# Projecting queries and keys as rows by tokens, rotated between two blocks of 128 rows

## The edit

The columns of the query and key weights are put in another order: the first block of 128 holds the first 8 numbers of each head, the second the last 8. Weights become the stationary side, so each product gives 128 rows by 512 tokens, rows being numbers of heads. The rotation then works between two blocks, and the transposes of queries and keys are gone. Their bias is added by ScalarE instead of VectorE. The products for the values share the first bank of the up product; queries and keys have two banks. The parts are stored by 12 transfers a chunk instead of one, into the same rows of DRAM as before. The rope table is laid out as rows by tokens. Cut where lines are only renamed, or where what is removed can be seen in the kernel above:

```diff
+    rope_sb = sb("rope_sb", [P, 2, CH])
+    qk = sb("qk", [P, BLOCKS, CH])
...
-    qk_bank = f.banks[:, 6, :]
-    v_bank = f.banks[:, 7, 0:D]
+    qk_banks = [f.banks[:, 6 + k, :] for k in range(2)]
+    v_bank = f.up[0][:, 0:D]
...
             def store_parts(j):
-                sp.wait_ge(part2_s, (j + 1) * TT)
-                dst = qk_dram[bass.ds(j // QC, 1), :, bass.ds((j % QC) * CH, CH)]
-                sp.dma_start(dst.rearrange("b (m p) t -> p (b m) t", p=P),
-                             parts[:, :, :, :].rearrange("p c m t -> p (c m) t")).then_inc(parts_out_s, 16)
+
+                sp.wait_ge(part2_s, (j + 1) * BLOCKS)
+                rows = qk_dram[bass.ds(j // QC, 1), :, bass.ds((j % QC) * CH, CH)].rearrange(
+                    "b (c w h f i) t -> c w f (b h) i t", c=PARTS, w=2, f=PAIR, i=HALF)
+                for c in range(PARTS):
+                    for which in range(2):
+                        for half in range(PAIR):
+                            sp.dma_start(rows[c, which, half], parts[:, c, which * PAIR + half, :]).then_inc(parts_out_s, 16)
...
                 if back:
-                    wait(sp, roped_s, (i - 1) * TT)
-                    sp.dma_start(rope_sb[:, :, :, :], rope[bass.ds((i - 1) * CH, CH), :].rearrange(
-                        "(t p) (a d) -> p t a d", p=P, a=2)).then_inc(rope_loaded_s, 16)
+                    wait(sp, roped_s, (i - 1) * BLOCKS)
+                    sp.dma_start(rope_sb[:, :, :], rope[:, :, bass.ds(((i - 1) % QC) * CH, CH)].rearrange(
+                        "a p t -> p a t")).then_inc(rope_loaded_s, 16)
                 if late:
                     store_parts(i - 2)
...
+            def rope_pair(j, which):
+
+                n = j * BLOCKS + which * PAIR
+                low, high = (qk[:, which * PAIR + half, :] for half in range(PAIR))
+                sin = rope_sb[:, 1, :]
+                pool.wait_ge(qk_biased_s, n + 2)
+                if which == 0:
                     pool.wait_ge(rope_loaded_s, (j + 1) * 16)
                 wait(pool, roped_s, n)
...
+                pool.tensor_tensor(qk_sin[:, 0, :], high, sin, ALU.mult).then_inc(rope_step_s, 1)
+                pool.tensor_tensor(qk_sin[:, 1, :], low, sin, ALU.mult).then_inc(rope_step_s, 1)
+                for half, op in ((0, ALU.subtract), (1, ALU.add)):
+                    pool.wait_ge(rope_step_s, n + half + 1)
+                    pool.wait_ge(cos_s, n + half + 1)
+                    wait(pool, rest_s, n + half + 1 - BLOCKS)
+                    pool.tensor_tensor(qk_rot[:, which * PAIR + half, :], qk_cos[:, half, :], qk_sin[:, half, :],
+                                       op).then_inc(roped_s, 1)
+
+            def second_part_late(j, m):
+
+                pool.wait_ge(rest_s, j * BLOCKS + m + 1)
+                pool.tensor_tensor(parts[:, 1, m, :], rest[:, m % 2, :],
+                                   w.consts[:, 3, 0:1].to_broadcast([P, CH]), ALU.mult).then_inc(part1_late_s, 1)
...
+            def last_part(j, m):
+
+                if m < 2:
+                    pool.wait_ge(part1_s, j * 2 + m + 1)
                 else:
...
+                    pool.wait_ge(part1_late_s, j * 2 + m - 1)
+                if m == 0:
+                    wait(pool, parts_out_s, j * PIECES)
+                pool.tensor_tensor(parts[:, 2, m, :], rest[:, m % 2, :], parts[:, 1, m, :],
+                                   ALU.subtract).then_inc(part2_s, 1)
...
+                    for m in (2, 3):
+                        second_part_late(i - 2, m)
+                        last_part(i - 2, m)
                 if ahead:
                     norm_root(pool, f, f.ln1, i + 1)
                 if back:
...
+                    rope_pair(i - 1, 0)
+                    for m in (0, 1):
+                        last_part(i - 1, m)
+                    rope_pair(i - 1, 1)
                 if front:
                     norm_root(pool, f, ln2, i)
...
+            def qk_block(j, m):
+
+                n = j * BLOCKS + m
+                if m == 0:
                     pe.wait_ge(x2_hi_s, (j + 1) * KD)
                     pe.wait_ge(x2_lo_s, (j + 1) * KD)
...
+                wait(pe, qk_biased_s, n - 1)
+                product(pe, qk_banks[m % 2], lambda c, k: wqkv_sb[c][:, k, m * P:(m + 1) * P],
+                        lambda c, k: x2nT[c][:, k, :], KD).then_inc(qk_s, 1)
+
+            def v_tile(j, t, front):
+
+                if t == 0 and front:
+                    pe.wait_ge(f.h_s, (j + 1) * FB + FB - 1)
+                wait(pe, v_biased_s, j * TT + t)
+                product(pe, v_bank, lambda c, k: x2nT[c][:, k, t * P:(t + 1) * P],
+                        lambda c, k: wqkv_sb[c][:, k, 2 * D:3 * D], KD).then_inc(v_s, 1)
 
...
             def step(i, front=False, back=False, late=False, ahead=False, load=False):
                 j = i - 1
                 split(i, 0, W1)
+                if front and late:
+                    pe.wait_ge(v_biased_s, j * TT)
                 for b in range(FB):
                     if front:
                         pe_up(pe, f, i, b)
                     if front and b == 0:
-                        if late:
-                            pe.wait_ge(rest_s, (j - 1) * TT + 2)
                         pe_turn_logits(pe, f, i)
                     if front and b == 1:
                         pe.wait_ge(f.top_s, (i + 1) * TT)
-                    if late and b < 2:
-                        turn_tile(j - 1, TT - 2 + b, False, i)
                     if back and b == 4:
-                        wait(pe, rest_s, j * TT)
                         pe.wait_ge(ln2.normed_s, (j + 1) * TT)
                         transpose_tokens(pe, f, x2n).then_inc(x2_t_s, 1)
                 split(i, 0, W2)
...
                     if t == 2 and ahead:
                         turn_ahead(i, back)
                     if back:
-                        qkv_tile(j, t)
-                    if back and t >= 2:
-                        turn_tile(j, t - 2, ahead, i)
+                        for m in ((0, 1), (2,), (3,), ())[t]:
+                            qk_block(j, m)
+                        v_tile(j, t, front)
                     if front and t == 3 and ahead:
                         pe_logits(pe, f, i + 1)
...
+            act.wait_ge(biases_s, 5 * 16)
+
+            def add_bias(j, m):
+                n = j * BLOCKS + m
+                act.wait_ge(qk_s, n + 1)
+                wait(act, roped_s, (j - 1) * BLOCKS + (m // PAIR + 1) * PAIR)
+                act.activation(qk[:, m, :], qk_banks[m % 2], ACT.Identity, bias=bqk_sb[:, m:m + 1]).then_inc(qk_biased_s, 1)
+
+            def first_part(j, m):
+                act.wait_ge(roped_s, j * BLOCKS + m + 1)
+                if m == 0:
+                    wait(act, parts_out_s, j * PIECES)
+                act.activation(parts[:, 0, m, :], qk_rot[:, m, :], ACT.Copy).then_inc(part0_s, 1)
+
+            def second_part(j, m):
+                act.wait_ge(rest_s, j * BLOCKS + m + 1)
+                act.activation(parts[:, 1, m, :], rest[:, m % 2, :], ACT.Copy).then_inc(part1_s, 1)
 
...
             def step(i, front=False, back=False, late=False, ahead=False, load=False):
                 j = i - 1
...
                     if front:
                         act_gelu(act, f, i, b)
                     if late and b < 2:
-                        first_part(j - 1, TT - 2 + b)
+                        first_part(j - 1, 2 + b)
                     if back and b == 4:
                         act.wait_ge(x2_t_s, j + 1)
-                        wait(act, qkv_s, j * TT)
+                        wait(act, qk_s, j * BLOCKS)
+                        wait(act, v_s, j * TT)
                         for k in range(KD):
                             take_hi(act, f, x2nT, k, x2_hi_s)
                 if front:
                     act_router_exp(act, f, i)
+                if back:
+                    add_bias(j, 0)
+                    add_bias(j, 1)
+                    first_part(j, 0)
+                    add_bias(j, 2)
+                    first_part(j, 1)
+                    second_part(j, 0)
                 if ahead:
                     act.wait_ge(f.xn_t_s, i + 2)
                     for k in range(KD):
                         take_hi(act, f, f.xnT, k, f.xn_hi_s)
                 if back:
-                    first_part(j, 0)
-                    second_part(j, 0)
-                    first_part(j, 1)
+                    add_bias(j, 3)
+                    second_part(j, 1)
                 if ahead:
                     act_take_logits(act, f, i + 1)
                     act_fetch_gelu(act, f)
...
                 if isinstance(i, int) and i == 0:
                     act_split(act, WQKV)
                     act_split(act, WO)
-                if back:
-                    second_part(j, 1)
             run(act, step)
 
         @block.vector
         def _(dve):
...
+            def v_bias(j, t):
```

(125 more changed lines are left out.)

## The program it belongs to

```python
x = x + 0.5 * ffn(layernorm(x))
x = x + attn(layernorm(x))
x = x + 0.5 * ffn(layernorm(x))

def attn(x):
    q, k, v = (split_heads(x @ W.T + b) for W, b in ((Wq, bq), (Wk, bk), (Wv, bv)))
    q, k = (u * cos + rotate_half(u) * sin for u in (q, k))   # rotate_half: (-second 8, first 8)
    return join_heads(softmax(q @ k.T * 0.25) @ v) @ Wo.T + bo

def ffn(x):
    gate = sum of the two largest of softmax(x @ router), made to sum to one
    return (gelu(x @ w1 + b1) @ w2 + b2) * gate
```

## Where the time went without the edit

| | |
|---|---|
| time, median of 3 runs | 3940.71 us (3938.62 to 4403.09) |
| profiled execution, its own time | 3938.45 us |
| its span | 3936.5 us |
| PE busy over the span | 3817.8 us (97%) |
| DVE busy | 3459.6 us (88%) |
| ACT busy | 2568.8 us (65%) |
| POOL busy | 577.9 us (15%) |

### Its profile

One profiled execution on the slowest core, in us unless ns is written; L12 is line 12 of the kernel. 1 busy time (PEld: TensorE's weight loads), 2 busy tenths in 40 slices (PEclk: granted clock), 3 DMA queues, 4 the chain that ended last, 5 costly groups with the idle time before them and its releaser, 6 DMA issues. The chain is left out here.

```text
span 3936.5 us, 117368 instructions
## 1 busy us (share of the span) xinstructions
PE 3817.8 (97%) x48928; PEld 2154.0 (55%) x48928; DVE 3459.6 (88%) x6452; ACT 2568.8 (65%) x3016; POOL 577.9 (15%) x971
## 2 busy tenths in 40 slices
PE   7999996999999999999999999999999999799999
PEld 6888883344444444454444444444444444388888
DVE  6988986899999999999999999999999999277775
ACT  4454450577777777777777777777777777544444
POOL 3776676000000000000000000000000000011111
PEclk9999996899999999999999999999999999899999
DMA  3333333311111111111111111111111000111211
GB/s 100 108 125 114 108 118 104 47 31 35 37 29 37 26 40 37 26 40 28 35 39 29 34 30 39 24 42 37 27 40 26 24 18 8 52 65 64 69 64 38
DMA packets 160942, 196.35 MB, mean 50 GB/s; under 512 B 22688, under 2 KB 123040, under 8 KB 160544
## 3 DMA queue, kind: packets, MB, share of 16 engines
q1 hardware_dynamic: 160544, 190.31, 17.8%
HBM read 113.98 MB, written 75.50 MB: 48 GB/s over the span
## 5 line engine op out<-in xcount | busy, mean ns | idle before, releaser
L1174 DVE TENSOR_REDUCE b_maxes<-b_banks 128x1 f32<-128x512 f32 x4096 | 2543.4, 683 | 141.7 <-PE b_banks L1034 46.9
L1147 ACT ACTIVATE b_probs<-b_banks 128x1024 f32<-128x1024 f32 x2048 | 1984.0, 1021 | 727.7 <-PE b_banks L1104 721.6
L1034 PE MATMUL b_banks<-b_k_stack,b_q_stack 96*32 96x512 bf16 x16384 | 1481.4, 385 | 30.7 <-DMA b_k_stack<-qk_dram 18.9
L1104 PE MATMUL b_banks<-b_q_stack,b_k_stack 99*32 99x512 bf16 x16384 | 1260.1, 379 | 2.1 <-ACT b_probs L1147 2.0
L1054 PE MATMUL b_banks<-b_probs,b_v 128*32 128x512 f32 x8192 | 1068.6, 592 | 0.6 <-ACT b_probs L1147 0.6
L1034 PEld LDWEIGHTS b_banks<-b_k_stack,b_q_stack 96*32 96x32 bf16 x16384 | 463.0, 95 | 921.5 <-DVE b_maxes L1174 417.0
L1104 PEld LDWEIGHTS b_banks<-b_q_stack,b_k_stack 99*32 99x32 bf16 x16384 | 467.7, 97 | 422.1 <-ACT b_probs L1147 21.8
L1011 POOL TENSOR_TENSOR b_shift_parts<-b_shift,b_one 128x16 bf16<-128x16 f32 x64 | 14.1, 221 | 2585.0 <-DVE b_shift L1177 2585.0
L1054 PEld LDWEIGHTS b_banks<-b_probs,b_v 128*32 128x32 f32 x8192 | 264.2, 111 | 196.2 <-ACT b_probs L1147 1.6
L192 PE MATMUL a_banks<-w_w_hi,a_hT_hi 128*128 128x256 f32 x512 | 149.3, 292 | 3.5 <-DVE a_hT_lo L323 2.2
L192 PE MATMUL c_banks<-w_w_hi,c_hT_hi 128*128 128x256 f32 x512 | 146.1, 285 | 2.1 <-issue 2.1
(11 more groups left out here) (164 smaller groups left out, 4058.9 us busy)
## 6 DMA issues: line engine op xcount, KB each, us to landing
qk_dram<-a_parts SPq DMA_DIRECT2D x16, 1536.0 KB, 6.0
b_q_stack<-qk_dram SPq DMA_DIRECT2D x90, 256.0 KB, 4.2
b_k_stack<-qk_dram SPq DMA_DIRECT2D x90, 256.0 KB, 4.2
v_dram<-a_v_sb SPq DMA_DIRECT2D x16, 1024.0 KB, 4.3
b_v<-v_dram SPq DMA_DIRECT2D x64, 256.0 KB, 4.0
ctx_dram<-b_ctx_sb SPq DMA_DIRECT2D x64, 256.0 KB, 3.1
c_raw<-ctx_dram SPq DMA_DIRECT2D x16, 1024.0 KB, 5.1
b_q_stack<-b_shift_t SPq DMA_DIRECT2D x768, 1.0 KB
```

The source lines that it names most:

```text
L1034: last = pe.matmul(bank[VW * c:VW * (c + 1), :], q_stack[0:SR, qat + VW * c:qat + VW * (c + 1)], k_stack[0:SR, kat:kat + CH], start=True, ...
L1104: last = pe.matmul(banks[VW * c:VW * (c + 1), j, :], k_stack[:, kat + VW * c:kat + VW * (c + 1)], q_stack[:, qat:qat + CH], start=True, st ...
L1147: act.activation(probs[:, kb % 2, 2 * half:2 * half + 2, :], banks[:, 2 * half:2 * half + 2, :], ACT.Exp, scale=SCORE_SCALE).then_inc(exp_ ...
L1174: dve.reduce_max(maxes[:, pair, piece:piece + 1], bank_of(n, place), axis=X).then_inc(freed_s, 1)
```

## Timing with the edit

The edit hardly moved the run time (+0.15%).

The changed kernel takes 3945.53 us (3942.55 to 3950.03) where the kernel before took 3939.39 us: the ratio is 1.0015, with a 95% interval of 1.0008 to 1.0022. It is a little slower, by about 6 us. 3902 us had been forecast. One slow execution of the kernel before, of 4403.09 us, is left out of the ratio.

What follows compares the result with a forecast made beforehand. The prediction took TensorE to bound the first phase, about 650 us: 3938.5 us, less 38.6 for transposes, plus 2 for new waits, about 3902 us; 8 times in 10 between 3880 and 3930.

Steps and rivals of the forecast that it cites:

- What the transposes cost: First phase, TensorE: 16 transposes a chunk go, 0.151 us each, 2.41 us a chunk, 38.6 us over 16 chunks.
- TensorE sets the step, so what leaves it is gained: First phase: TensorE, busy 197.92 us of 200, is the limit, so all 38.6 us lie on the path.
- The other engines can follow: First phase: VectorE loses four 682 ns bias additions a chunk to ScalarE; its 1214 ns cosine product becomes shorter.
- The wait for the shared bank of the values is hidden: First phase: the values' bank is freed behind each down product, so its wait should be hidden; no separate size.
- Twelve stores in place of one: First phase: 12 stores a chunk replace one of 1536 KB; their buffer is wanted again only some half a step later.
- The named way to the other side: First phase: ScalarE's bias additions, ahead of the next chunk's high parts, delay TensorE 3 us a chunk, 48 us: 3950 us.
- the chain from there to the last store: First phase's tail: a chain over ScalarE, GpSimd and VectorE keeps about its old length; given no gain.

## Looking back

### Why the prediction was wrong

The main cause: the change did take the transposes off TensorE, but it put two cosine products, in place of one, between VectorE's first and second bias addition for the values, and GpSimd's sine products of the rotation run beside them and hold them up. The second bias then comes 10.48 us after the first in the steady steps, where it came after 7.9 to 8.0 us, and TensorE, whose third value product needs it, waits 1.0 us a step. The hold itself is not new: in the kernel before, the cosine product in that place took 1.25 us, and one begun while GpSimd stood idle takes 0.68. The steady step was 37.10 us before and 37.30 us after the change. With GpSimd's two sine products of the first pair cut to an eighth of their columns, and nothing else altered, the second bias came after 8.60 us, the step was 35.69 us, and the whole program took 3923.91 us, 13.7 less than the kernel before in the same runs, where the changed kernel takes 6.1 more. The gain of 1.41 us a step is about the price of the transposes, 1.54 us a chunk. Of the 6.1 us that the change lost, some 3.5 are another matter: the last store of the phase, now twelve transfers, is issued in 7.65 us in place of 0.37.

Point by point:

- **What the transposes cost.** The prediction took 2.41 us a chunk, from the busy time of their group over its count, 38.6 us in all. This term was mis-sized. With every transpose issued twice in the kernel before, 256 more of them cost 24.7 us: 0.097 us each, 1.54 us a chunk. In the changed kernel TensorE's busy time over the first phase fell by 18.9 us (598.18 to 579.26), less than half of 38.6. Records of matmuls overlap their neighbours: in the kernel before, four transposes start at 425.83 us and last until 426.43, but the next matmul has started at 426.19:

```profile
425.83 0.60 PE L611 MATMUL a_banks<-w_ident,a_qk_rot 128*128 128x128 f32 x4
426.19 0.48 PE L192 MATMUL a_banks<-a_xnT_hi,w_w_hi 128*128 128x512 f32 x1
```

  That is 0.36 us for four from start to start. The Trainium skill, "TensorE: Matmul & The Clock Gate", Part 2 (what happens when you issue a matmul), says that the drain of one matmul overlaps the fill of the next; these rows, four transposes of 0.60 us with the next matmul begun after 0.36, are in line with it, though the ends of matmul records are modelled.

- **TensorE sets the step, so what leaves it is gained.** For the kernel before this was right: with twelve of sixteen transposes left out its step fell by 0.96 us, and the time by 9.5 us. For the changed kernel it was wrong: TensorE idled 15.4 us of 360 in the steady state (360 - 344.62 busy), against 3.1 before.

- **The other engines can follow.** The prediction had VectorE lose four bias additions a chunk and its cosine product become a shorter one, and gave all new waits together 2 us. This is the step that failed. VectorE did lose its four bias additions, and was less busy (310.5 us of 360 in place of 322.3). But the cosine product did not become shorter: 1360 ns in the mean, 1214 before, and two of them took 3.29 us in the stretch that leads to the second value bias. Begun while GpSimd stood idle, the same operation took 0.68 us. Cutting this pair to 64 of 512 columns shortened it only to 2.38 us; cutting GpSimd's sine products, with VectorE's work untouched, brought it down to 1.41 us. So the excess was the hold by GpSimd and not VectorE's own work. The Trainium skill, "SBUF — State Buffer", section "Who interferes with whom", says that a VectorE instruction with two inputs in SBUF contends with a GpSimd instruction that reads SBUF, and it calls this contention an exclusive lock. The cosine product has two such inputs, and these runs agree: 3.29 us for the pair beside the full sine products, 1.41 us beside the cut ones.

- **The wait for the shared bank of the values is hidden.** It was not: TensorE stood 1.0 us a step before the third value product. A second bank did not hide it either: with one for the second value product the wait moved to the fourth, and the step stayed at 37.30 us. With VectorE's biases moved forward in its order the wait moved on to the first up product of the next step, 2.4 us a step, and the time grew to 3966.81 us.

- **Twelve stores in place of one.** In the steady state they are harmless, as forecast, although they stand behind the longest wait of the list, ScalarE's 6.6 us a step: with one store as before that wait became one for the rotation at the same place, and the step stayed at 37.33 us. At the end of the phase they are not: nothing is left to hide the issue, and the attention's first load comes 9.88 us after the last store began, where it came after 6.40 us. This 3.5 us was left out of the sum.

- **The named way to the other side,** that ScalarE's bias additions delay TensorE by 3 us a chunk and the time comes to 3950 us, did not happen, though the time came near it: TensorE waited for VectorE.

The sum by what was measured: at the last of the regular steps the changed kernel was 2.8 us behind, the chain from there to the last store gave +0.2 us (it kept its length, as forecast), the last store +3.5; together 6.5 us at the attention's start, and 6.1 us between the medians of the times. The two profiled executions themselves are 9.4 us apart (3947.81 and 3938.45); the rest, which came after the attention's start, lies in phases that the change leaves alone, and no run explains them. Three more parts are not settled. TensorE's 0.4 to 0.45 us a step before the first product of queries, for the low parts from VectorE, was not there before and stayed in all variants of the changed kernel (with VectorE's order altered in five steps only); it was not tried by itself. VectorE's 2.09 us of idle time before the first value product was not tried either. And no arrangement was tried that keeps all the work and takes GpSimd's products out of VectorE's way.

### What to carry to other kernels

Price what leaves an engine from start to start, or by doubling it where the engine is the limit, not by the busy time of its group. When a change moves operations between VectorE and GpSimd, look at what will run beside what: an operation that is held shows as a longer one and not as a wait, so neither the busy share nor the list of waits names the culprit. Count what stands on an engine, at its held length, between two results that another engine waits for. To find what holds an operation, cut the columns of the operation, and then those of its neighbour, and see which one brings its length down.

### What the runs showed of the hardware that was not expected

- A two-input VectorE product of 128x64 took 1232 ns beside GpSimd's products; one of 128x512, begun while GpSimd stood idle, took 0.68 us. With GpSimd's products cut to 128x64 instead, two of 128x512 took 1.41 us together.
- The normalisation of the next chunk, one scalar operation on 128x256 with one tensor input, took 901 ns in the changed kernel (763 before), while the same operation on the other normalisation took 411 ns. Why was not tested.
- The longest wait in the list, 59.7 us over nine steps, ScalarE's for the store, was worth nothing: with the parts stored by one transfer it was gone, and the step was 37.33 us in place of 37.30.
- Twelve transfers of 128 KB took 7.65 us to issue, one after the other on one queue; one transfer of 1536 KB took 0.37 us to issue and some 6 us to land.
